# Weighing the values of two steps together in every second step of an attention and expert kernel

## The chip, the cores and the metric

The kernel runs on the 8 cores of one Trainium2 chip. Each core works alone on its part of the input; no data goes from core to core. The metric is device time in microseconds (us) of the slowest core. A core has engines that each work through their own list of instructions in order and meet at semaphores: TensorE (PE in the profile; PEld is its weight load), VectorE (DVE), ScalarE (ACT), GpSimd (POOL), and SyncE (SP), which here only issues DMAs.

## The reference, cut to what matters

```python
x = L0_attn_x                       # (4, 1024, 128)
xn = _layernorm(x, axis=-1)
x = x + _L0_attn_ref(xn, w_in, w_gate, b_gate, amplitudes, sharpness, offsets) \
      + _L0_ffn_ref(xn, w1, w2, router_w)

# attention: 16 heads of 8 channels, b = 4, s = 1024
k, v, q = jnp.split(x @ w_in, 3, axis=-1)
scores = jnp.einsum('bhqd,bhkd->bhqk', q, k) * scale
scores = scores + _tisa_bias(amplitudes, sharpness, offsets, s)[None]
weights = jax.nn.softmax(scores, axis=-1)
attn = jnp.einsum('bhqk,bhkd->bhqd', weights, v)
gated = out @ w_gate + b_gate
a, g = jnp.split(gated, 2, axis=-1)
return a * jax.nn.sigmoid(g)

# experts: 8, the best two of each token, silu(x w1) * (x w1') then w2
out = jnp.einsum('tei,ehi,te->th', y, w2, combine)
```

A core takes one half (512 queries, 4 tiles of 128) of one of the 4 sequences, with all 1024 keys.

## The kernel before, in words

After a prologue of some 30 us (layer norm, projections, router, bias table) one loop runs over `k in range(LAST)`. Its first 64 steps (`STEPS = H * QT`, 16 heads times 4) are written out for each engine separately, so each engine's order is fixed by the code. A head has four steps. In step k of the loop TensorE does, in this order:

- `scores(k)` (line 683): the scores of one tile of 128 queries against 1024 keys, two bf16 matmuls into PSUM banks 0 and 1. VectorE adds the bias to them and takes the row maxima (`add_max`, line 924); each bank has to be read before its next scores.
- `weigh(k - 12)` (line 723): the exponentials of one step (two tiles of 128 keys by 512 queries) times the values, fp32, with the array cut into four column tiles of 32. It waits for the exponential of that step (`s_e`) and, at the start of a head, for the copy of the head before (`s_ev`).
- `key_scores(k - 8)` (line 708): the same scores once more with keys on the partitions and the row maxima already subtracted, for two tiles of 128 keys, into banks 2 and 3. These must have been emptied of the step before.
- then, in some steps, the transposing of a head's maxima (lines 734 and 737, steps with k%4=2), a gate layer of an expert (lines 208 to 210, steps 11, 15, ... 39), an up layer (same lines, one step later), tiles of the down projection (line 269), and from step 47 the transposing of a head's output (line 751).

Of the two tiles of `key_scores` both go by ScalarE and GpSimd in steps with k%4=0, and in the others the first goes by VectorE (`add`, line 941), the second by ScalarE and GpSimd. ScalarE copies its tile out of PSUM (`move`, line 1064), and GpSimd adds the bias (line 597). ScalarE's order in its step k is: `keep_out` of a finished head (line 1046, k%4=3), `tanh` of an expert (line 242, k%4=0), `move` of the tiles of `key_scores(k - 8)`, `copy_max` (lines 1053 and 1057, k%4=2), and last `expo(k - 10)` (line 1071), the exponential of both tiles of a step at once, into one of six buffers `pT`, which must have been weighed before it is filled again. Line 503 is a DMA by SyncE that puts the maxima beside the queries.

After step 63 the drain follows, with its own list of weighs (`drain_weighs`), then the gate projection and the output.

The lists are made by code like this on every engine; the constants are:

```python
T_LAG, E_LAG, PV_LAG, MAX_AT = 8, 10, 12, 6
Z_BUF, PT_BUF, ST_BUF = 4, 6, 3
PATTERN = [(G_, G_), (V, G_), (V, G_), (V, G_)]
```

Of the kernel before, what the change touches and what calls it, by code (L numbers as in the profile page):

```python
# [21 lines left out]

def fused_layer(nc, x_q, x_k, w_in, w_gate, b_gate, bias_cols, head_mask, w1T, w2T, rT, out):
    _, QT, D = x_q.shape
    KT = x_k.shape[1]
    Q, S = QT * P, KT * P
    HC, _, NC = bias_cols.shape
    H = HEADS
    HCOL = head_mask.shape[2]
# [28 lines left out]
    with ExitStack() as ctx:  # L58
# [165 lines left out]
        def gate(pe, u):  # L224
            pe.wait_ge(s_wl, u // 2 + 1)
            pe.wait_ge(s_xl, 1)
            if unit_before(u) is not None:
                pe.wait_ge(s_gs, unit_before(u) + 1)
            elif unit_banks(u)[0] == 2:
                pe.wait_ge(s_vc, KT // 4)  # L230
            first_layer(unit_banks(u)[0], u // 2, slice(u % 2 * P, u % 2 * P + P), s_g)

        def up(pe, u):
            if unit_before(u) is not None:
                pe.wait_ge(s_y, unit_before(u) + 1)
            first_layer(unit_banks(u)[1], u // 2, slice(I + u % 2 * P, I + u % 2 * P + P), s_u)
# [75 lines left out]
        STEPS = H * QT  # L312
        T_LAG, E_LAG, PV_LAG, MAX_AT = 8, 10, 12, 6
# [91 lines left out]
        def is_step(k):  # L405
            return 0 <= k < STEPS
# [4 lines left out]
        def head_at(k, at):  # L411

            h, r = divmod(k - at, QT)
            return h if r == 0 and 0 <= h < H else None

        def drain_weighs(k):

            first = last = k - PV_LAG
            if k >= WEIGH_SOONER:
                last += 1  # L420
            if k > WEIGH_SOONER:
                first += 1
            return [i for i in range(first, last + 1) if is_step(i)] if k >= STEPS else []

        def units(at, k):
            return [u for u in range(UNITS) if at[u] == k]
# [5 lines left out]
        def turns(k):  # L432

            return sum(h * QT + MAX_AT <= k for h in range(H))

        def out_bank(h):

            return B_OUT if h < H - 1 else B_UP
# [8 lines left out]
        with nc.Block() as block:  # L447
# [168 lines left out]
            def _(pe):  # L616
# [57 lines left out]
                def scores(k):  # L674
                    h, t = divmod(k, QT)
                    if t == 0:
                        pe.wait_ge(s_rl[h % ROWS], rows_count(h))
                    for n in range(2):
                        if k:
                            pe.wait_ge(s_m, 2 * k + n - 1)  # L680
                        elif n == 1:
                            pe.wait_ge(s_vc, 1)
                        nc.tensor.matmul(ps[:, n, :], qs[0:KC, h % ROWS, t * P:(t + 1) * P],  # L683
                                         ks[0:KC, h % ROWS, n * 512:(n + 1) * 512],
                                         start=True, stop=True).then_inc(s_s, 1)

                def key_scores(k):
                    h, t = divmod(k, QT)
                    if t == 0:
                        if by_copy(h):  # L690
                            pe.wait_ge(s_mc, h + 1)
                        else:
                            pe.wait_ge(s_mr[h % ROWS], max_loads(h))
                        pe.wait_ge(s_one, ROWS)
                    if k == 0:
                        pe.wait_ge(s_vc, KT // 4)
                        pe.wait_ge(s_y, EARLY_PAIR[-1] + 1)
                    for n in range(2):
                        if k:
                            last = 2 * before(k) + n  # L700
                            if k == FOUR:
                                pe.wait_ge(s_m, 2 * STEPS - 1 + n)
                            elif adders[last] == V:
                                pe.wait_ge(s_da, by_vector[last])
                            else:
                                pe.wait_ge(s_mvd, moved[last])
                        kt = 2 * t + n
                        nc.tensor.matmul(ps[:, key_bank(k) + n, :], ks[0:MR.stop, h % ROWS, kt * P:(kt + 1) * P],  # L708
                                         qs[0:MR.stop, h % ROWS, :], start=True, stop=True).then_inc(s_t, 1)

                def weigh(k):
                    h, t = divmod(k, QT)
                    bank = out_bank(h)
                    if t == 0 and h:
                        if h < H - 1:
                            pe.wait_ge(s_ev, h)
                        else:
                            pe.wait_ge(s_an, H // HG - 1)
                    pe.wait_ge(s_e, k + 1)
                    for n in range(2):  # L720
                        kt = 2 * t + n
                        for j in range(QT):
                            mm = nc.tensor.matmul(ps[VC * j:VC * j + VC, bank, 0:P], vu[:, kt, h, :],  # L723
                                                  pT[:, k % PT_BUF, n, j * P:(j + 1) * P],
                                                  start=(kt == 0), stop=(kt == KT - 1), tile_position=(0, VC * j))
                    mm.then_inc(s_pv, 1)

                def turn_max(h, k):
                    pe.wait_ge(s_mp, SPLIT * (h + 1))
                    if gates(k):  # L730
                        pe.wait_ge(s_gs, gates(k))
                    if by_copy(h):
                        for t in range(QT):
                            mm = nc.tensor.matmul(ps[MR, B_MAX, t * P:(t + 1) * P], m2[:, :, t], ident_b[:, :],
                                                  start=True, stop=True, tile_position=(0, MR.start))
                    else:
                        mm = nc.tensor.matmul(ps[0:MPART * QT, B_MAX, 0:P], m2[:, :, :].rearrange("p n t -> p (n t)"),
                                              ident_b[:, :], start=True, stop=True, tile_position=(0, 0))
                    mm.then_inc(s_mt, 1)
# [14 lines left out]
                def gate_bias(c, n):  # L754

                    bank = (B_VALUE, B_SIGM)[c][n]
                    pe.wait_ge(s_late, 48)
                    pe.wait_ge(s_onef, 1)
                    if bank == B_MAX:
                        pe.wait_ge(s_mc, H)  # L760
                    elif bank >= key_bank(STEPS - 2):
                        pe.wait_ge(s_da, by_vector[-3])
                    else:
                        pe.wait_ge(s_da, by_vector[-1])
                    nc.tensor.matmul(ps[:, bank, 0:2 * D], ones_f[:, :], bg[:, c, :, :].rearrange("a t d -> a (t d)"),  # L765
                                     start=True, stop=False)


                for k in range(LAST):
                    if is_step(k):  # L770
                        scores(k)
                    if is_step(k - PV_LAG) and k < STEPS:
                        weigh(k - PV_LAG)
                    if is_step(k - T_LAG):
                        key_scores(k - T_LAG)
                    if (h := head_at(k, MAX_AT)) is not None:
                        turn_max(h, k)
                    for i in drain_weighs(k):
                        if i == STEPS - 2:
                            gate_bias(0, 0)  # L780
                        weigh(i)
                        if i == STEPS - 1:
                            gate_bias(1, 1)
                    for u in units(GATE_AT, k):
                        if turns(k):
                            pe.wait_ge(s_mc, turns(k))
                        gate(pe, u)
                    for u in units(UP_AT, k):
                        up(pe, u)
                    for e, tile in ((e, tile) for e in range(E) for tile in range(QT) if DOWN_AT[e][tile] == k):  # L790
                        down(pe, e, tile)
                    for h in (h for h in range(H) if TURN_AT[h] == k):
                        turn_out(h)
                        if h == H - 1:
                            gate_bias(1, 0)
                            gate_bias(0, 1)
# [354 lines left out]
```

## Time and profile before

| | |
|---|---|
| time, median of 3 runs | 192.0 us (191.94 to 192.96) |
| the profiled execution, its own time | 191.59 us |
| its span on the slowest core (core 7) | 189.8 us; the other cores 187.7 to 189.3 |
| mean granted TensorE clock | 0.98 to 0.99 of full speed on every core |
| busy: PE, DVE, ACT, POOL | 174.2, 166.1, 137.8, 128.4 us (92, 88, 73, 68% of the span) |
| matmuls of line 723 (`weigh`) | 1024 records, 41.0 us |
| exponentials, line 1071 | 64, 67.3 us, 1061 ns each |
| moves of line 1064 | 70, 39.7 us, 588 ns each |

The span goes from a core's first instruction to its last; the time of an execution is a little longer. A busy time is the union of an engine's instructions, so overlapping matmuls count once. Starts of matmuls are more exact than their ends, which are modelled; distances are therefore read from start to start. A note in square brackets behind a timeline row is the idle time of that engine before it, and what ended it.

### The profile page before, as it was taken

The numbers are of one execution on the slowest core, as the hardware profiler recorded it, in microseconds if no ns is written. First come the engines' busy times: TensorE is split into PE (matmuls) and PEld (weight loads), VectorE is DVE, ScalarE is ACT, GpSimd is POOL, SyncE is SP. The second block draws the span as 40 slices with busy tenths as digits, with TensorE's granted clock in tenths as the row PEclk, the third lists the DMA queues.
The fourth block names the chain that finished last, engine by engine and source line by source line (L and its number), as shares of the span: only waits on it lengthen the run. The fifth ranks groups of instructions, "written<-read, shape, count | busy, mean of one in ns | idle before, by whom it ended". The sixth has DMA issues, their size and how long they took to land.

```text
span 189.8 us, 4849 instructions; the slowest of 8 cores (187.7 to 189.8 us)
## 1 busy us (share of the span) xinstructions
PE 174.2 (92%) x1697; PEld 100.6 (53%) x1697; DVE 166.1 (88%) x459; ACT 137.8 (73%) x211; POOL 128.4 (68%) x141
## 2 busy tenths in 40 slices
PE   3979957998998999999999999999999999988993
PEld 3933934786853454555555456544544444434562
DVE  6899539899899999899989998999999999989823
ACT  4996542222238898879888988888889998998921
POOL 8428057594279969677985988698979998970000
PEclk9999995799999999999999999999999999999999
DMA  5699386929920606242433336170624510000001
GB/s 132 122 263 330 79 172 110 365 59 261 236 73 14 181 21 188 35 167 35 168 79 127 97 104 166 37 172 37 178 54 167 158 46 4 0 4 0 5 0 55
DMA packets 8074, 21.36 MB, mean 113 GB/s; under 512 B 1422, under 2 KB 3602, under 8 KB 7922
## 3 DMA queue, kind: packets, MB, share of 16 engines
q1 hardware_dynamic: 7474, 20.69, 39.8%
q10 hardware_dynamic: 576, 0.36, 1.1%
q8 instruction: 13, 0.21, 0.4%
q14 instruction: 11, 0.09, 0.2%
HBM read 18.95 MB, written 1.64 MB: 108 GB/s over the span
## 4 chain that ended last, share of the span: by engine, by line
PE 64%; DVE 20%; DMA 7%; issue 4%; ACT 2%; SPq 1%; ACTq 0%; DVEq 0%
PE ps L723 14%; PE ps L708 12%; PE ps L683 12%; DVE biased_s L924 9%; PE ps L269 8%; PE ps L208 4%; PE ps L209 4%; PE ps L210 4%; DMA bias<-bias_rel 3%; DVE z L941 3%; DMA x_keys<-x_k 3%; DVE xn L834 2%; PE ps L621 1%; PE ps L765 1%; DVE xT L839 1%
## 5 line engine op out<-in xcount | busy, mean ns | idle before, releaser
L597 POOL TENSOR_TENSOR z<-st,bias 128x512 f32<-128x512 f32 x70 | 88.6, 1287 | 16.7 <-ACT st L1064 16.5
L924 DVE CUSTOM_DVE_ANT_0 biased_s<-ps,bias 128x512 f32<-128x512 f32 x128 | 82.8, 686 | 7.7 <-PE ps L683 3.8
L1071 ACT ACTIVATE pT<-z 128x1024 f32<-128x1024 f32 x64 | 67.3, 1061 | 0.5 <-issue 0.2
L1064 ACT COPY st<-ps 128x512 f32<-128x512 f32 x70 | 39.7, 588 | 15.8 <-PE ps L708 14.6
L683 PE MATMUL ps<-ks,qs 72*128 72x512 bf16 x128 | 41.5, 390 | 5.2 <-DVE negmax L924 4.8
L723 PE MATMUL ps<-pT,vu 128*32 128x128 f32 x1024 | 41.0, 278 | 0.9 <-ACT oT L1046 0.9
L941 DVE TENSOR_TENSOR z<-ps,bias 128x512 f32<-128x512 f32 x58 | 38.7, 686 | 1.4 <-PE ps L708 1.2
L708 PE MATMUL ps<-qs,ks 98*128 98x512 bf16 x128 | 38.7, 384 | 1.1 <-DMA qs<-mT 0.7
L723 PEld LDWEIGHTS ps<-pT,vu 128*32 128x32 f32 x1024 | 24.3, 109 | 22.3 <-issue 19.8
L242 ACT ACTIVATE th<-ps 128x512 f32<-128x512 f32 x16 | 9.5, 596 | 17.7 <-PE ps L210 17.7
L683 PEld LDWEIGHTS ps<-ks,qs 72*128 72x128 bf16 x128 | 11.6, 100 | 20.2 <-DVE negmax L924 14.0
L269 PE MATMUL ps<-w2s,yu 128*128 128x128 f32 x128 | 19.1, 281 | 0.4 <-DVE weighted L277 0.4
L269 PEld LDWEIGHTS ps<-w2s,yu 128*128 128x128 f32 x128 | 17.3, 191 | 3.1 <-DVE yu L257 0.9
L208 PE MATMUL ps<-xh,w1h 128*128 128x512 f32 x32 | 18.2, 569 | 0.7 <-ACT qs L1053 0.7
L305 POOL TENSOR_TENSOR w1l<-bias,w1h 128x512 fp32r<-128x512 f32 x8 | 10.0, 1267 | 11.0 <-DVE comb L917 7.4
L708 PEld LDWEIGHTS ps<-qs,ks 98*128 98x128 bf16 x128 | 7.8, 98 | 14.4 <-issue 10.5
L209 PE MATMUL ps<-xl,w1h 128*128 128x512 f32 x32 | 13.4, 419 | 0.0
L210 PE MATMUL ps<-xh,w1l 128*128 128x512 f32 x32 | 13.3, 416 | 0.0
L629 PE MATMUL ps<-ident 128*128 128x128 f32 x60 | 9.8, 337 | 2.9 <-POOL ident L551 2.9
L249 DVE SCALAR_TENSOR_TENSOR gsig<-th,ps 128x512 f32<-128x512 f32 x16 | 11.0, 686 | 1.4 <-ACT th L242 1.3
L284 POOL TENSOR_TENSOR x_own<-x_own,weighted 128x512 f32<-128x512 f32 x8 | 10.3, 1284 | 2.6 <-DVE weighted L277 2.6
L257 DVE SCALAR_TENSOR_TENSOR yu<-gsig,ps 128x512 f32<-128x512 f32 x16 | 10.9, 682 | 0.3
(112 smaller groups left out, 166.0 us busy)
## 6 DMA issues: line engine op xcount, KB each, us to landing
bias<-bias_rel SPq DMA_DIRECT2D x15, 704.0 KB, 6.4
bias<-w1T SPq DMA_DIRECT2D x4, 512.0 KB, 8.5
ks<-k_parts SPq DMA_DIRECT2D x14, 144.0 KB
w2s<-w2T SPq DMA_DIRECT2D x1, 1024.0 KB, 11.8
qs<-q_parts SPq DMA_DIRECT2D x14, 72.0 KB
k_parts<-parts_k SPq DMA_DIRECT2D x1, 768.0 KB, 7.5
bias<-bias_rel SPq DMA_DIRECT2D x1, 512.0 KB, 6.1
q_parts<-parts_q SPq DMA_DIRECT2D x3, 128.0 KB, 7.1
```

The lines of the kernel that those rows point to most:

```text
L208: nc.tensor.matmul(ps[:, bank, :], w1h[:, e, cols], xh[:, :], start=True, stop=False)
L209: nc.tensor.matmul(ps[:, bank, :], w1h[:, e, cols], xl[:, :], start=False, stop=False)
L210: nc.tensor.matmul(ps[:, bank, :], w1l[:, e, cols], xh[:, :], start=False, stop=True).then_inc(done, 1)
L269: mm = nc.tensor.matmul(ps[:, B_FFN, t * P:(t + 1) * P], yu[:, (2 * e + i) % YU_BUF, t * P:(t + 1) * P], w2s[:, e, i, :], start=(i == 0), ...
L597: nc.gpsimd.tensor_tensor(z[:, k % Z_BUF, n, :], st[:, at % ST_BUF, :], bias[:, (k // QT) % BIAS_BUF, off:off + Q], ALU.add).then_inc(s_ga, 1)
L683: nc.tensor.matmul(ps[:, n, :], qs[0:KC, h % ROWS, t * P:(t + 1) * P], ks[0:KC, h % ROWS, n * 512:(n + 1) * 512], start=True, stop=True).t ...
L708: nc.tensor.matmul(ps[:, key_bank(k) + n, :], ks[0:MR.stop, h % ROWS, kt * P:(kt + 1) * P], qs[0:MR.stop, h % ROWS, :], start=True, stop=T ...
L723: mm = nc.tensor.matmul(ps[VC * j:VC * j + VC, bank, 0:P], vu[:, kt, h, :], pT[:, k % PT_BUF, n, j * P:(j + 1) * P], start=(kt == 0), stop ...
L924: nc.vector.tensor_tensor_reduce(biased_s[:, n, :], ps[:, n, :], bias[:, h % BIAS_BUF, off:off + 512], -1.0, HIGHEST, ALU.add, ALU.min, ne ...
L941: nc.vector.tensor_tensor(z[:, k % Z_BUF, n, :], ps[:, key_bank(k) + n, :], bias[:, h % BIAS_BUF, off:off + Q], ALU.add).then_inc(s_da, 1)
L1064: nc.scalar.copy(st[:, at % ST_BUF, :], ps[:, key_bank(i // 2) + i % 2, :]).then_inc(s_mvd, 1)
L1071: nc.scalar.activation(pT[:, k % PT_BUF, :, :], z[:, k % Z_BUF, :, :], ACT.Exp).then_inc(s_e, 1)
```

## The change

TensorE weighs two steps in each even loop step, and none in the odd ones. In step k (even) it weighs k - 12, as before, and k - 11, which stood in step k + 1. No instruction is added or taken away, and the lists of the other engines are the same.

```diff
                 for k in range(LAST):
                     if is_step(k):
                         scores(k)
-                    if is_step(k - PV_LAG) and k < STEPS:
+                    if k % 2 == 0 and is_step(k - PV_LAG) and k < STEPS:
                         weigh(k - PV_LAG)
+                        weigh(k - PV_LAG + 1)
                     if is_step(k - T_LAG):
                         key_scores(k - T_LAG)
                     if (h := head_at(k, MAX_AT)) is not None:
```

TensorE's list in loop steps 12 and 13, where expert layers run beside attention. L683 is `scores`, L723 `weigh`, L708 `key_scores`, L208 to L210 an up layer. Before:

```order
L683 MATMUL ps<-ks,qs 128x512 x2
L723 MATMUL ps<-pT,vu 32x128 x8
L708 MATMUL ps<-qs,ks 128x512 x2
L208 MATMUL ps<-xh,w1h 128x512
L209 MATMUL ps<-xl,w1h 128x512
L210 MATMUL ps<-xh,w1l 128x512
L683 MATMUL ps<-ks,qs 128x512 x2
L723 MATMUL ps<-pT,vu 32x128 x8
L708 MATMUL ps<-qs,ks 128x512 x2
```

and now:

```order
L683 MATMUL ps<-ks,qs 128x512 x2
L723 MATMUL ps<-pT,vu 32x128 x16
L708 MATMUL ps<-qs,ks 128x512 x2
L208 MATMUL ps<-xh,w1h 128x512
L209 MATMUL ps<-xl,w1h 128x512
L210 MATMUL ps<-xh,w1l 128x512
L683 MATMUL ps<-ks,qs 128x512 x2
L708 MATMUL ps<-qs,ks 128x512 x2
```

The eight matmuls of the second step's weigh now stand ahead of the first step's key scores and of the up layer.

TensorE's list in loop steps 54 and 55, after the experts, with what each instruction waits for (`exp_done` is the exponential's semaphore, `max_done` VectorE's maxima, `scores_moved` ScalarE's move, `out_kept` the copy of a head's output). L737 transposes maxima, L751 a head's output. Before:

```order
L683 MATMUL ps<-ks,qs 128x512 [waits max_done] x2
L723 MATMUL ps<-pT,vu 32x128 [waits exp_done]
L723 MATMUL ps<-pT,vu 32x128 x7
L708 MATMUL ps<-qs,ks 128x512 [waits bias_added_by_vector]
L708 MATMUL ps<-qs,ks 128x512 [waits scores_moved]
L737 MATMUL ps<-ident_b,m 8x128 [waits gate_sigmoid_done,max_split_step]
L751 MATMUL ps<-ident,oT 128x128 [waits out_kept]
L683 MATMUL ps<-ks,qs 128x512 [waits max_done] x2
L723 MATMUL ps<-pT,vu 32x128 [waits exp_done]
L723 MATMUL ps<-pT,vu 32x128 x7
L708 MATMUL ps<-qs,ks 128x512 [waits bias_added_by_vector]
L708 MATMUL ps<-qs,ks 128x512 [waits scores_moved]
```

and now:

```order
L683 MATMUL ps<-ks,qs 128x512 [waits max_done] x2
L723 MATMUL ps<-pT,vu 32x128 [waits exp_done]
L723 MATMUL ps<-pT,vu 32x128 x7
L723 MATMUL ps<-pT,vu 32x128 [waits exp_done]
L723 MATMUL ps<-pT,vu 32x128 x7
L708 MATMUL ps<-qs,ks 128x512 [waits bias_added_by_vector]
L708 MATMUL ps<-qs,ks 128x512 [waits scores_moved]
L737 MATMUL ps<-ident_b,m 8x128 [waits gate_sigmoid_done,max_split_step]
L751 MATMUL ps<-ident,oT 128x128 [waits out_kept]
L683 MATMUL ps<-ks,qs 128x512 [waits max_done] x2
L708 MATMUL ps<-qs,ks 128x512 [waits bias_added_by_vector]
L708 MATMUL ps<-qs,ks 128x512 [waits scores_moved]
```

The second wait for an exponential has moved from behind the key scores of step 54 to ahead of them.

## Rows read from the trace of the kernel before

**Rows 1.** The page's chain of work that ended last, by engine.

```profile
PE 64%; DVE 20%; DMA 7%; issue 4%; ACT 2%; SPq 1%; ACTq 0%; DVEq 0%
```

**Rows 2.** Busy time by stretch: PE, PEld, DVE, ACT, POOL; clock, DMA share, GB/s.

```profile
61.00:127.00 66.00, 65.62 (x716) 34.74 (x708) 62.30 (x168) 56.56 (x91) 53.72 (x57) 1.00 0.40 109
127.00:165.00 38.00, 36.91 (x433) 17.37 (x429) 36.74 (x107) 34.69 (x56) 34.53 (x37) 1.00 0.31 90
```

**Rows 3.** Timeline, TensorE, steps 16 and 17: start, length (us), engine, line.

```profile
69.89 0.60 PE L708 MATMUL ps<-qs,ks 98*128 98x512 bf16 x2
...
71.04 0.61 PE L683 MATMUL ps<-ks,qs 72*128 72x512 bf16 x2
71.58 0.64 PE L723 MATMUL ps<-pT,vu 128*32 128x128 f32 x16
72.15 0.60 PE L708 MATMUL ps<-qs,ks 98*128 98x512 bf16 x2
72.59 0.63 PE L683 MATMUL ps<-ks,qs 72*128 72x512 bf16 x2
```

**Rows 4.** Timeline, TensorE, step 9: scores and key scores with no weigh.

```profile
54.30 0.60 PE L683 MATMUL ps<-ks,qs 72*128 72x512 bf16 x2
...
54.73 0.59 PE L708 MATMUL ps<-qs,ks 98*128 98x512 bf16 x2
```

**Rows 5.** Timeline, TensorE, in the drain: two weighs in a row.

```profile
175.86 1.08 PE L723 MATMUL ps<-pT,vu 128*32 128x128 f32 x32
```

**Rows 6.** Timeline, steps 14 to 16: TensorE's key scores, then ScalarE.

```profile
65.21 0.61 PE L708 MATMUL ps<-qs,ks 98*128 98x512 bf16 x2
...
65.86 0.59 ACT L1064 COPY st<-ps 128x512 f32<-128x512 f32 x1
66.34 0.25 ACT L1057 CAST mT<-ps 8x128 bf16<-8x128 f32 x1
66.50 1.05 ACT L1071 ACTIVATE pT<-z 128x1024 f32<-128x1024 f32 x1
...
68.75 1.06 ACT L1071 ACTIVATE pT<-z 128x1024 f32<-128x1024 f32 x1
69.71 0.59 ACT L242 ACTIVATE th<-ps 128x512 f32<-128x512 f32 x1
```

**Rows 7.** Timeline, step 48: key scores, both moves, the exponential.

```profile
139.66 0.60 PE L708 MATMUL ps<-qs,ks 98*128 98x512 bf16 x2
...
140.09 1.07 ACT L1064 COPY st<-ps 128x512 f32<-128x512 f32 x2 [0.20 <-PE ps L708]
141.05 1.07 ACT L1071 ACTIVATE pT<-z 128x1024 f32<-128x1024 f32 x1
```

**Rows 8.** Timeline, drain: TensorE instructions that waited for ScalarE.

```profile
174.43 0.27 ACT L1046 COPY oT<-ps 128x128 f32<-128x128 f32 x1
...
174.75 0.38 PEld L723 LDWEIGHTS ps<-pT,vu 128*32 128x32 f32 x16 [1.24 <-ACT oT L1046]
...
181.86 0.27 ACT L1046 COPY oT<-ps 128x128 f32<-128x128 f32 x1 [0.82 <-PE ps L723]
...
182.34 0.14 PEld L751 LDWEIGHTS ps<-ident,oT 128*128 128x128 f32 x1 [0.33 <-ACT oT L1046]
```

**Rows 9.** Timeline, TensorE, the key scores of steps 42 and 62.

```profile
127.15 0.60 PE L708 MATMUL ps<-qs,ks 98*128 98x512 bf16 x2
...
165.34 0.60 PE L708 MATMUL ps<-qs,ks 98*128 98x512 bf16 x2
```

**Rows 10.** Timeline, TensorE, the key scores of steps 20 and 21.

```profile
78.41 0.60 PE L708 MATMUL ps<-qs,ks 98*128 98x512 bf16 x2
...
81.11 0.60 PE L708 MATMUL ps<-qs,ks 98*128 98x512 bf16 x2
```

**Rows 11.** Waits: who for whom; us in total, times, longest.

```profile
PEld ps L723 <- ACT pT L1071: 0.8, 2, 0.4
```

**Rows 12.** Busy time by stretch, the drain; columns as in rows 2.

```profile
171.00:189.00 18.00, 14.71 (x212) 9.26 (x210) 11.19 (x21) 10.55 (x16) 0.00 (x0) 1.00 0.05 16
```

## The prediction

> **What bounds the kernel now.** I read the chain of waits first, then busy time by stretch, then the timeline of single steps. The chain is mostly TensorE, with VectorE second [rows 1]. By stretch the reader sees two regimes [rows 2]. From 61 to 127 us, where the expert layers run beside attention, TensorE is busy 65.6 of 66 us, VectorE 62.3, ScalarE 56.6. From 127 to 165 us it is 36.9, 36.7 and 34.7 of 38: nobody has much room. So a gain on TensorE could be worth something in the first stretch, and a new wait anywhere costs in both.
>
> Three names for a loop step k on TensorE: S is `scores(k)`, W a `weigh`, T is `key_scores(k-8)`. ScalarE, in its own step k, moves the tiles of T out of PSUM (one or two copies) and then takes the exponential of step k-10. Steps go in fours, one head: ScalarE moves two tiles in a step with k%4=0, one in the others.
>
> **What the change saves on TensorE.** A W after an S starts 0.54 us behind it (71.04 to 71.58), and T starts 0.57 behind W [rows 3]; T after S without a W between starts 0.43 behind it [rows 4]. Two W together are 1.08 us long [rows 5], one is 0.64 [rows 3], so a second W adds 0.44, not 0.57. A pair of steps saves 0.13 + 0.11 = 0.24 us of TensorE. Loop steps 12 to 62 hold 26 pairs: 26 x 0.24 = 6.2 us, if TensorE were all that counted. The Trainium skill (TensorEngine Tiling, Key Properties) says that changing the tiling mode drains TensorE. W uses 32-column tiles, S and T full width, and the change halves these switches; that rule speaks for a gain, and the trace has it at 0.24 us a pair.
>
> **What the change adds.** It adds no instruction. But W(k-11), which now stands in step k, needs the exponential that ScalarE computes in its step k-1, behind the moves of T of step k-1. Before, every W used an exponential of ScalarE's step k-2, a whole step old; that is why TensorE waited for an exponential only twice, 0.8 us together [rows 11]. Behind the waiting W on TensorE stands T of step k, and ScalarE's next moves wait for that T. This closes a loop through two engines, once a pair:
>
> T (even) -> ScalarE: move, exp -> move of the odd step's T, exp -> W -> T (even, two steps on).
>
> Its length from rows. Pair from a k%4=2 step: T at 65.21, move at 65.86 (0.65), copy of the maxima 66.34 (0.48), exp 66.50 (0.16) [rows 6]. An exp holds ScalarE 0.96 until the next may start (68.75 to 69.71) [rows 6]. Then the kept output, 0.27 long [rows 8] with 0.1 of overlap as between the copies: 0.17. Sum to there 2.42. The odd step's T must have come by then: T to T of a full step is 2.26 (69.89 to 72.15) [rows 3], less W 0.57 and 0.11 is 1.58, plus 0.65 until its move is 2.23; it has. Then move 0.48, exp 1.06 to its end, 0.05 until TensorE starts (174.43+0.27 to 174.75) [rows 8], and W to T 0.57. Sum 2.42+0.48+1.06+0.05+0.57 = 4.58.
>
> Pair from a k%4=0 step: T at 139.66, two moves from 140.09 (0.43), exp 141.05 (0.96) [rows 7], 0.96 until the next; then 0.48+1.06+0.05+0.57. Sum 4.51. In three of these pairs (steps 20, 28, 36) a down projection and the up layer put the odd T late: 2.70 before (78.41 to 81.11) [rows 10], now 2.02, plus 0.65 is 2.67 instead of 2.35: 4.83.
>
> VectorE needs about 8.4 us a head with the experts and 7.4 without (busy share of rows 2 times 8.9 and 7.6 us a head, from T of steps 14, 42 and 62 at 65.21, 127.15 and 165.34 [rows 6, 9]); the new head takes at least 9.09. It will wait for TensorE, not the other way. GpSimd's adds feed an exponential two steps later and stay covered. The two-step slack of the pT buffers is kept: exp(k-10) needs W(k-16), which comes no later than in step k-4. The output of a head is complete one step earlier, so its copy, before held by TensorE, no longer waits: in the sum already.
>
> **The sum.** T of step 14 starts at 65.21 [rows 6], that of step 62 at 165.34 [rows 9]: 100.13 us for 24 pairs, 4.17 a pair. After: 12 x 4.58 + 9 x 4.51 + 3 x 4.83 = 110.04 us, so +9.9. Steps 12 to 14 get the same 0.41 a pair, twice (the first W that waits, and the first pair): +0.8. Step 63 loses its W and the drain begins up to 0.6 earlier: -0.6. Together +10.1 us. The profiled execution took 191.6 us with a span of 189.8, so 201.7; on the median of the runs, 192.0, it is 202.1. Most of it falls after 127 us: there a head took 7.6 us and now takes 9.1, five heads, about +7; before 127 us it took 8.9 and now 9.2 on average.
>
> Two terms are not shown directly. The handshake from an exponential's end to a waiting W: 0.05 from one row; the other ScalarE-to-TensorE wait in the drain shows 0.21 (181.86+0.27 to 182.34) [rows 8]. I take 0.05, the nearer case, since it is the same W. With 0.21 it is 25 x 0.16 = 4 us more, 206. From below: if ScalarE had room enough that only the latency behind the odd T counted, a pair would be TensorE's own way from even to odd T, plus 0.65+0.48+1.06+0.05+0.57 = 2.81. The first is 1.58 with a gate or up layer, some 0.1 more beside down tiles, and without the experts about 1.1 (0.44 from T to S [rows 3], 0.43 to T, 0.2 for a small transpose). So 4.5 for the 14 pairs with experts, 0.3 more in three of them, and 4.0 for the ten after: 103.9 us, +3.8, in all about 195.6.
>
> The Trainium skill (TensorE: Matmul & The Clock Gate, Step-by-step) says TensorE pulls weight loads ahead of matmuls in flight. If the second W's first load ran during the wait, about 0.1 a pair, 2.6 us in all, would be saved. In this trace the weight load of the waiting W started at 174.75, only after the kept output [rows 8], so I give it nothing.
>
> **Rivals.**
> 1. Faster: the exponential comes in time and only the cheaper order counts. For it: 0.24 us a pair, and TensorE full in the first stretch. Against it: the second W would stand at 0.54+0.44 = 0.98 behind S, and with the 0.44 from T to S before it 1.42 us behind the odd T (some 0.7 more with a gate layer between), where the exponential ends after 2.19. VectorE's idle time caps the gain: 3.7+1.3 us in rows 2. That gives 187. It decides from the point where odd T to exp end is below 1.42. Chance 0.04.
> 2. A short wait only: the new wait is paid, but ScalarE does not queue behind its own even exponential: 195.6, as above. Against it: right after a shorter odd step, ScalarE's program has the even exponential ahead of the odd move, strictly in order. Chance 0.14.
> 3. Gain and loss cancel: with experts the new head is only 3% longer than the old; if the second stretch were carried by VectorE after all, the time would be 191 to 193. Against it: VectorE has 1.7 us of room in a head of 9.1. Chance 0.04.
> 4. The clock falls as TensorE idles more. For it: after 127 us its work fills about 75% of a head. Against it: in the drain it was busy 14.7 of 18 us at full granted clock [rows 12]. At half clock W and T in the loop cost up to 0.6 more a pair in the ten late pairs: 208. Chance 0.06.
>
> The change does what it says: no weigh is lost, as steps 12 to 62 cover all 52 before the drain.
>
> **How the numbers follow.** The forecast, ScalarE and TensorE in one loop, 202, gets 0.72. Likeliest time 202.2. Range 196 to 207: its low end lies at rival 2, its high end is the 0.21 handshake and 1 us; it leaves out rivals 1, 3 and 4, half of rival 2, and little more of the first. About 0.5% can be told from no change here. Slower: 0.72+0.14+0.06 = 0.92. Same 0.04 (rival 3), faster 0.04 (rival 1).
>
> **What would show it.** In the changed profile: waits of L723 on the exponential (L1071) in nearly every pair, some 25 of them, 0.3 to 1.3 us each; ScalarE between two even T working without a gap from the first move to the second exponential, then idle about 1 us, ended by L708 (20 to 25 us in all); after 127 us a head of four steps at 9.1 us, and with experts 9.1 to 9.4; VectorE waiting for L683 or L708, its busy share down to about 82%; granted clock 1.00. S to T without W at 0.43, and 1.08 for two W where nothing waits. Wrong if L723 hardly waits for L1071, if heads after 127 us stay under 8.3 us, or if GpSimd or a DMA ends the waits.

## The result, and the profile after

The changed kernel takes 204.72 us (median of 4 runs, 203.86 to 205.74), the kernel before beside it 192.48 us (median of 4, 191.94 to 193.35). The ratio is 1.0633 with a 95% interval of 1.0565 to 1.0702: slower, by 12.2 us. The forecast said 202.2 us, with 196 to 207 as its range, so the kind of result and the range hold, and the likeliest value is 2.5 us short. The profiled execution took 204.81 us; its slowest core, core 7, spans 203.0 us (before 189.8), the others 199.3 to 202.7. In some executions, whatever the kernel, cores of one die or of both run some 10% longer at a lower granted clock; such executions are left out of the ratios, and such cores out of the stage times below.

The page of the profile after, parts 1, 2 and 4: busy time, the granted clock in 40 slices, and the chain that ended last.

```profile
PE 177.6 (87%) x1697; PEld 102.6 (51%) x1697; DVE 166.6 (82%) x459; ACT 134.3 (66%) x211; POOL 128.8 (63%) x141
...
PEclk9999999999999999999999999999999999969978
...
PE 49%; DVE 21%; ACT 12%; issue 9%; DMA 6%; SPq 1%; ACTq 0%; DVEq 0%
```

The number of instructions has not changed. In the chain, TensorE has gone from 64% to 49% and ScalarE from 2% to 12% [rows 1]: a second engine is now part of what sets the end. The clock row holds a surprise for later: it is full over the whole loop and low only in slices 36, 39 and 40, in the drain.

The waits of core 7 after: who for whom; us in total, times, longest.

```profile
ACT st L1065 <- PE ps L708: 32.5, 33, 1.6
...
PEld ps L723 <- ACT pT L1072: 12.6, 29, 1.0
```

TensorE's weigh now waits for an exponential 29 times, 12.6 us together; before it was twice, 0.8 us [rows 11]. The moves of ScalarE in turn wait 32.5 us for the key scores of TensorE. Each engine waits for the other, as in a loop.

The timeline after, core 7, steps 50 to 52 (a turn of the loop, from one even step's key scores to the next): start, length in us, engine, line, and in brackets the idle time and what ended it.

```profile
148.32 0.60 PE L708 MATMUL ps<-qs,ks 98*128 98x512 bf16 x2
...
148.96 0.58 ACT L1065 COPY st<-ps 128x512 f32<-128x512 f32 x1 [1.27 <-PE ps L708]
149.44 0.25 ACT L1058 CAST mT<-ps 8x128 bf16<-8x128 f32 x1
...
149.60 1.05 ACT L1072 ACTIVATE pT<-z 128x1024 f32<-128x1024 f32 x1
149.60 0.60 PE L708 MATMUL ps<-qs,ks 98*128 98x512 bf16 x2
...
150.56 0.24 ACT L1047 COPY oT<-ps 128x128 f32<-128x128 f32 x1
150.70 0.57 ACT L1065 COPY st<-ps 128x512 f32<-128x512 f32 x1
...
151.18 1.05 ACT L1072 ACTIVATE pT<-z 128x1024 f32<-128x1024 f32 x1
...
151.27 0.65 PE L723 MATMUL ps<-pT,vu 128*32 128x128 f32 x16
...
152.28 0.64 PE L723 MATMUL ps<-pT,vu 128*32 128x128 f32 x16 [0.36 <-ACT pT L1072]
...
152.86 0.61 PE L708 MATMUL ps<-qs,ks 98*128 98x512 bf16 x2
...
153.29 1.07 ACT L1065 COPY st<-ps 128x512 f32<-128x512 f32 x2 [1.06 <-PE ps L708]
```

Read ScalarE's rows from top to bottom: move at 148.96, copy of the maxima, exponential, kept output, the odd step's move, the second exponential, which ends at 151.18 + 1.05 = 152.23. It has no idle time inside the chain. The odd step's key scores started at 149.60; with the 0.64 us that the even step's needed until their move (148.32 to 148.96) they could have been moved at 150.24, and ScalarE came at 150.70: they don't count. The second weigh starts 0.05 after the exponential has ended, the key scores 0.58 later, and the loop closes 4.54 us after it began. The next turn, from step 52, ends at 157.38: 9.06 us for the four steps.

The key scores of steps 14, 42, 62 and 64 after, and below them those of step 64 before (timeline, TensorE, core 7 of each; where a row says x1, its window ended before the second of the two matmuls):

```profile
65.10 0.39 PE L708 MATMUL ps<-qs,ks 98*128 98x512 bf16 x1
...
130.01 0.39 PE L708 MATMUL ps<-qs,ks 98*128 98x512 bf16 x1
...
175.49 0.61 PE L708 MATMUL ps<-qs,ks 98*128 98x512 bf16 x2
...
178.63 1.03 PE L708 MATMUL ps<-qs,ks 98*128 98x512 bf16 x2 [1.35 <-DMA qs<-mT]
```

```profile
168.47 0.60 PE L708 MATMUL ps<-qs,ks 98*128 98x512 bf16 x2 [0.72 <-DMA qs<-mT]
```

From such rows comes the table on which everything below rests. Its stages run from one key scores' start to another's, on cores whose granted clock was full in that stage; the last runs from the key scores of step 71 to the end of the span and is given for all cores.

| stage (steps), us | 11–14 | 14–42 | 42–62 | 62–64 | 71–end |
|---|---|---|---|---|---|
| before | 6.11 | 61.93 | 38.20 | 3.1 | 11.6 |
| after | 7.33 | 64.93 | 45.50 | 3.1 | 11.6, on 5 of 8 cores 13.1–13.2 |
| forecast for after | 6.9 | 64.6 | 45.5 | 2.5 | 11.6 |

The span of core 7 grew by 13.2 us. Steps 14 to 62 took 165.34 − 65.21 = 100.13 us [rows 6, 9] and take 175.49 − 65.10 = 110.39: +10.26. The steps from 11 to 14 add 1.22. Up to step 11, core 7 gained 1.33 us (key scores of step 11 at 59.10 before, 57.77 after), by the clock: from 20 to 40 us it was 0.83 before and 1.00 after. Steps 62 to 64 add nothing. The drain behind step 64 adds the last 3.0 us, half of it in steps 64 to 66 (3.90 us instead of 2.39) and half in the last stage (13.2 instead of 11.6), and that is clock. Busy time by stretch after, core 7, the late loop and then the drain; columns as in rows 2:

```profile
131.00:178.00 47.00, 39.50 (x437) 17.92 (x435) 38.36 (x110) 35.17 (x60) 35.88 (x37) 1.00 0.20 62
...
176.00:180.00 4.00, 2.65 (x16) 0.91 (x19) 3.86 (x11) 3.86 (x7) 2.71 (x3) 0.83 0.02 5
180.00:184.00 4.00, 4.00 (x58) 1.81 (x49) 2.91 (x5) 1.83 (x3) 0.20 (x1) 0.74 0.00 0
...
192.00:196.00 4.00, 4.00 (x46) 2.63 (x46) 0.55 (x2) 1.16 (x3) 0.00 (x0) 0.96 0.00 0
196.00:200.00 4.00, 3.85 (x21) 3.66 (x19) 1.32 (x4) 0.94 (x3) 0.00 (x0) 0.61 0.00 0
```

In the late loop TensorE is busy 39.5 of 47 us at full clock. In the drain, the key scores at 178.63 are 1.03 us long where 0.60 is usual, and the 16 gate matmuls at the end take 3.08 instead of 2.02:

```profile
196.77 3.08 PE L813 MATMUL ps<-wg,attnT 128*128 128x128 f32 x16
```

That is the lower of the two levels, 1.2 GHz. It was lowered in stretches in which TensorE had just been busy 2.65 of 4 us, with a pause of 1.35 for a DMA, but also behind one in which it was busy all the time. Core 6, which kept the full clock at the end, spans 199.3 us.

### The profile page after: what moved, and what is told of

It reads as the page before. It is cut to its first block, busy times and chain, and to the rows that moved or that the text cites. A ratio compares the mean times of both kernels' runs of the same rounds, so it can differ in the third digit from the quotient of the medians.

```text
span 203.0 us, 4849 instructions; the slowest of 8 cores (199.3 to 203.0 us)
## 1 busy us (share of the span) xinstructions
PE 177.6 (87%) x1697; PEld 102.6 (51%) x1697; DVE 166.6 (82%) x459; ACT 134.3 (66%) x211; POOL 128.8 (63%) x141
## 4 chain that ended last, share of the span: by engine, by line
PE 49%; DVE 21%; ACT 12%; issue 9%; DMA 6%; SPq 1%; ACTq 0%; DVEq 0%
PE ps L723 14%; DVE biased_s L925 9%; PE ps L708 9%; ACT pT L1072 7%; PE ps L683 6%; PE ps L269 6%; DMA x_keys<-x_k 3%; PE ps L208 3%; PE ps L210 3%; PE ps L209 3%; ACT st L1065 3%; DVE z L942 3%; DMA bias<-bias_rel 2%; DVE xn L835 2%; DVE weighted L277 1%
## 5 line engine op out<-in xcount | busy, mean ns | idle before, releaser
L925 DVE CUSTOM_DVE_ANT_0 biased_s<-ps,bias 128x512 f32<-128x512 f32 x128 | 82.9, 685 | 13.9 <-PE ps L683 11.5
L1065 ACT COPY st<-ps 128x512 f32<-128x512 f32 x70 | 39.4, 584 | 32.5 <-PE ps L708 32.5
L683 PE MATMUL ps<-ks,qs 72*128 72x512 bf16 x128 | 42.5, 383 | 8.0 <-DVE negmax L925 5.2
L723 PE MATMUL ps<-pT,vu 128*32 128x128 f32 x1024 | 40.4, 281 | 5.4 <-ACT pT L1072 4.4
L708 PE MATMUL ps<-qs,ks 98*128 98x512 bf16 x128 | 40.1, 390 | 2.2 <-DMA qs<-mT 1.4
L723 PEld LDWEIGHTS ps<-pT,vu 128*32 128x32 f32 x1024 | 25.0, 110 | 21.5 <-ACT pT L1072 12.6
L683 PEld LDWEIGHTS ps<-ks,qs 72*128 72x128 bf16 x128 | 11.9, 98 | 27.3 <-DVE negmax L925 18.4
L708 PEld LDWEIGHTS ps<-qs,ks 98*128 98x128 bf16 x128 | 9.8, 98 | 18.9 <-issue 6.1
L208 PE MATMUL ps<-xh,w1h 128*128 128x512 f32 x32 | 16.8, 526 | 0.7 <-ACT qs L1054 0.7
L210 PE MATMUL ps<-xh,w1l 128*128 128x512 f32 x32 | 12.6, 393 | 0.0
L209 PE MATMUL ps<-xl,w1h 128*128 128x512 f32 x32 | 12.5, 391 | 0.0
L284 POOL TENSOR_TENSOR x_own<-x_own,weighted 128x512 f32<-128x512 f32 x8 | 10.3, 1284 | 3.0 <-DVE weighted L277 3.0
```

The source lines that it names most:

```text
L208: nc.tensor.matmul(ps[:, bank, :], w1h[:, e, cols], xh[:, :], start=True, stop=False)
L209: nc.tensor.matmul(ps[:, bank, :], w1h[:, e, cols], xl[:, :], start=False, stop=False)
L210: nc.tensor.matmul(ps[:, bank, :], w1l[:, e, cols], xh[:, :], start=False, stop=True).then_inc(done, 1)
L925: nc.vector.tensor_tensor_reduce(biased_s[:, n, :], ps[:, n, :], bias[:, h % BIAS_BUF, off:off + 512], -1.0, HIGHEST, ALU.add, ALU.min, ne ...
L1065: nc.scalar.copy(st[:, at % ST_BUF, :], ps[:, key_bank(i // 2) + i % 2, :]).then_inc(s_mvd, 1)
```

## The experiments

The theory from here on: a weigh that is one step younger puts ScalarE's queue (move, exponential, move, exponential) and TensorE's queue in one loop. Rivals: the weighs standing together cost by themselves; ScalarE's order of work, not the age, is at fault; the granted clock. Three kernels undo one part of the change each, one leaves it out after step 42, one has the wait in every step, and one is a control on the kernel before; four more ask about the clock at the end. Where nothing else is said, a diff is against the changed kernel.

**Pairs in the odd steps.** The weighs still stand together, but none is younger than before: the pair stands in the step in which the younger weigh stood before.

```diff
-                    if k % 2 == 0 and is_step(k - PV_LAG) and k < STEPS:
+                    if k % 2 == 1 and is_step(k - PV_LAG - 1) and k < STEPS:
+                        weigh(k - PV_LAG - 1)
                         weigh(k - PV_LAG)
-                        weigh(k - PV_LAG + 1)
```

> The same 26 pairs of weighs, but in odd loop steps: weigh(k-13) and weigh(k-12) in step k odd, so that the second weigh of a pair uses an exponential that is a whole ScalarE step old, as in the kernel before. Theory 'loop' (the second weigh waits for an exponential that stands behind the odd step's move on ScalarE, and the next key scores wait behind it): the wait is gone, at most 2 us of L723 waiting for L1071 are left, a head of four steps takes 7.6 us after the experts and 8.5 to 8.9 with them, time 187 to 193 us. Rival 'bunching' (two weighs in a row ahead of the key scores starve VectorE and ScalarE, whatever the age of the exponential): about 9 us a head as in the changed kernel, 200 us or more. Cheaper order (0.24 us less TensorE a pair): if TensorE sets the pace with the experts, up to 3.5 us under before.

It took 196.26 us (7 runs) against 191.64: a ratio of 1.0234, 1.0207 to 1.0261. Over half of the loss is gone, but the time is not back, and there is no gain. Core 1, whose last stage took 11.6 us, shows where the time goes. Its timeline in the late stretch, TensorE and VectorE:

```profile
141.59 0.69 DVE L942 TENSOR_TENSOR z<-ps,bias 128x512 f32<-128x512 f32 x1 [0.59 <-PE ps L708]
...
142.34 0.20 PEld L708 LDWEIGHTS ps<-qs,ks 98*128 98x128 bf16 x2 [0.52 <-DVE z L942]
...
143.87 0.81 PEld L723 LDWEIGHTS ps<-pT,vu 128*32 128x32 f32 x32 [0.23 <-issue]
143.88 1.08 PE L723 MATMUL ps<-pT,vu 128*32 128x128 f32 x32
```

Two weighs take 1.08 us and no longer wait for ScalarE. But in the step with the pair, VectorE waits 0.59 us for key scores that come late behind it; in the step without, TensorE is early and waits 0.52 us until VectorE has emptied the bank. Over the whole span of core 1 these two waits grow from 1.0 to 4.6 us (VectorE) and from 1.4 to 7.4 us (TensorE's weight loads). So steps 42 to 62 take 39.97 us instead of 38.20, steps 14 to 42 take 62.17 instead of 61.93, and steps 62 to 64 take 3.8 instead of 3.1, while the first stage is 0.4 shorter. Nothing of the time saved by switching less reaches the time. Of the 4.6 us over the kernel before, 2.3 are in these stages; the rest is the clock in the drain, where 5 of 8 cores took 13.1 to 14.6 us for the last stage instead of 11.6. With it the expectation's upper end, 193, was missed by 3 us.

**The exponential ahead of the moves.** TensorE's order stays as changed; ScalarE takes the exponential of its step before it moves that step's tiles.

```diff
+                    if is_step(k - E_LAG):
+                        expo(k - E_LAG)
                     for i in tiles_of(k - T_LAG, G_):
                         move(i)
                     if (h := head_at(k, MAX_AT)) is not None and k >= T_LAG:
                         copy_max(h)
-                    if is_step(k - E_LAG):
-                        expo(k - E_LAG)
```

> TensorE's list as in the changed kernel; ScalarE takes the exponential of a step ahead of the moves of that step, not behind them. Theory 'loop': the way from an even step's key scores to the second weigh shrinks from 4.5 us (moves, exp, odd move, exp, weigh) to 0.43+0.96+1.06+0.05+0.57 = 3.07 us, shorter than TensorE's own 3.8 to 4.4 us a pair, so the wait goes and the time falls to 188 to 194 us. If only the latency behind the odd key scores counted and not ScalarE's queue, the same. Rival 'bunching': stays at 200 us or more.

200.79 us, ratio 1.0496 (1.0464 to 1.0529). The loop did what was expected: steps 14 to 62 take 102.8 us on the cores with full clock instead of 110.4, and cores 0 and 6 span 191.7 and 192.4 us. The time was missed, because on five cores the clock fell behind step 62. Core 7, busy time by stretch (columns as in rows 2):

```profile
140.00:160.00 20.00, 18.19 (x215) 8.76 (x213) 19.15 (x57) 16.60 (x28) 17.34 (x20) 1.00 0.34 97
160.00:175.00 15.00, 12.22 (x143) 5.13 (x141) 13.49 (x38) 12.46 (x21) 12.66 (x14) 0.92 0.01 1
175.00:190.00 15.00, 15.00 (x210) 7.86 (x206) 9.29 (x16) 9.50 (x13) 0.00 (x0) 0.84 0.01 2
```

That core spans 199.0 us. On it TensorE waits for an exponential 6 times, 2.4 us in all, instead of 29 times. So the wait needs both: the young weigh, and the moves ahead of the exponential.

**A wait in every step.** Each step keeps its one weigh, but all are one step younger: the wait without the bunching, twice as often. The copy and the transposing of a head's output are placed by the same constant and move one step earlier with it.

```diff
-        T_LAG, E_LAG, PV_LAG, MAX_AT = 8, 10, 12, 6
+        T_LAG, E_LAG, PV_LAG, MAX_AT = 8, 10, 11, 6
...
-                    if k % 2 == 0 and is_step(k - PV_LAG) and k < STEPS:
+                    if is_step(k - PV_LAG) and k < STEPS:
                         weigh(k - PV_LAG)
-                        weigh(k - PV_LAG + 1)
```

> The kernel before with PV_LAG 11: one weigh a step, but each uses the exponential of ScalarE's previous step. Theory 'loop': now every step closes the loop, 0.65+0.48+1.06+0.05+0.57 = 2.81 us a step (3.07 where two tiles are moved), 11.5 us a head of four steps with and without experts, so about +21 us in the 5.25 heads after the experts and +21 in the 7.75 with them: 230 to 236 us. If the experts' work on TensorE hid the wait, 211 to 216 us. If the age of the exponential did not matter, 192.

256.36 us, ratio 1.3388 (1.3343 to 1.3433). The direction is right and the size missed by more than 20 us. First the timeline of core 0 at full clock, then its busy time by stretch:

```profile
160.89 0.60 PE L708 MATMUL ps<-qs,ks 98*128 98x512 bf16 x2
...
163.13 0.64 PE L723 MATMUL ps<-pT,vu 128*32 128x128 f32 x16 [0.75 <-ACT pT L1071]
163.71 0.60 PE L708 MATMUL ps<-qs,ks 98*128 98x512 bf16 x2
...
166.76 0.60 PE L708 MATMUL ps<-qs,ks 98*128 98x512 bf16 x2
...
160.00:180.00 20.00, 13.40 (x155) 6.62 (x155) 13.23 (x37) 11.67 (x20) 12.11 (x13) 1.00 0.24 87
180.00:200.00 20.00, 16.44 (x118) 6.70 (x122) 10.50 (x31) 9.82 (x15) 10.00 (x12) 0.50 0.14 48
200.00:220.00 20.00, 16.54 (x117) 5.84 (x109) 9.87 (x28) 8.88 (x14) 8.64 (x9) 0.50 0.00 0
```

A step is 2.8 and 3.05 to 3.1 us long here in turn, 11.77 us a head, where 11.5 was worked out: the step with the copy of the maxima was undersized. From 180 to 231 us TensorE then runs at half clock, although it is busy 16.4 of 20 us, and a step takes 3.7 to 3.9 us. Before the clock fell, TensorE had been busy 13.4 of 20 us; in the stretches in which before and the changed kernel keep it, 36.9 of 38 [rows 2] and 39.5 of 47. What the loop alone costs is in the steps at full clock: 12 heads of 11.77 us are 141 us for steps 14 to 62, where before takes 100, and steps 11 to 14 add 2.6. These 44 us stand beside the +42 of the expectation, and would give 236 us. The other 21 of the 65 us are put down to the clock; no kernel here has this loop at full clock to the end.

**The control: the kernel before with the exponential first.** The edit is that of the second experiment, made on the kernel before.

> Control for the second run: the kernel before with ScalarE's exponential ahead of its moves. Every theory expects no more than 1.5 us either way, since no weigh waits for an exponential there; a move comes up to 1 us later where ScalarE is behind, which could hold key scores back and cost 1 to 3 us.

202.38 us, ratio 1.0627 (1.0568 to 1.0685), where 1.5 us, at most 3, were expected: this expectation fell. On cores 0 and 6 (full clock in the loop, spans 191.5 and 191.6) some 3 us are lost, 2.4 of them in steps 42 to 62. Core 0:

```profile
144.83 1.06 ACT L1071 ACTIVATE pT<-z 128x1024 f32<-128x1024 f32 x1 [2.46 <-DVE z L941]
...
146.42 0.39 PE L708 MATMUL ps<-qs,ks 98*128 98x512 bf16 x1 [1.39 <-ACT st L1064]
```

With the exponential first, ScalarE stands still for 2.46 us until VectorE has added the bias, the move behind it is late, and TensorE waits 1.39 us for that move's bank. On other cores the clock fell in the same stretch; core 4, at 0.71 from 140 to 160 us and 0.84 from 160 to 180, spans 200.4 us, 9 more than core 0; 7.6 of these fall in steps 42 to 66, the rest before step 11. So the second experiment's order is no free repair, and its time can't be read without this one. Read beside it, the two differ in the pairs alone: steps 11 to 62 take 109.8 us with the pairs and 109.3 without them (core 0 of each). With the exponential ahead of the moves the change costs 0.4 us there, where it costs 11.5 with the moves ahead.

**The second weigh on old data.** The order of TensorE is exactly that of the changed kernel, ScalarE's too, but the second weigh of a pair reads, and waits for, the exponentials of the first.

```diff
-                def weigh(k):
+                def weigh(k, source=None):
+                    source = k if source is None else source
...
-                    pe.wait_ge(s_e, k + 1)
+                    pe.wait_ge(s_e, source + 1)
...
-                                                  pT[:, k % PT_BUF, n, j * P:(j + 1) * P],
+                                                  pT[:, source % PT_BUF, n, j * P:(j + 1) * P],
...
                         weigh(k - PV_LAG)
-                        weigh(k - PV_LAG + 1)
+                        weigh(k - PV_LAG + 1, k - PV_LAG)
```

> The changed kernel, every list as it is, except that the second weigh of a pair reads the exponentials of the first weigh's step and waits for those alone; the values of the odd steps' exponentials are thus not weighed. It takes the new wait away and nothing else. Theory 'loop': the key scores of steps 14 and 62 come closer by 8 us or more (110.4 us apart in the changed kernel, 100.1 before), some 101.5 to 103 us apart as in the two runs that moved the exponential out of the way; time 191 to 197 us, the upper part if TensorE's clock falls in the drain. Rival 'bunching': 108 us or more apart, 202 us or more.

197.81 us, ratio 1.0282 (1.0234 to 1.033). The stages at full clock are 6.97, 63.27 and 39.44 us. This splits the loss of steps 11 to 62, 1.22 + 3.00 + 7.30 = 11.5 us. The wait for the young exponential costs what this kernel is faster than the changed one: 0.36 + 1.66 + 6.06 = 8.1 us. The pair's position costs what is left against the kernel before: 0.86 + 1.34 + 1.24 = 3.4 us. Without the wait the change is still a loss. The second experiment breaks the loop on ScalarE instead and comes to the same stages (6.97, 63.27 and 39.5 us). The two costs are not two terms of the changed kernel's pace: there the loop sets the length of 20 of the 24 turns from step 14 to 62, and the 3.4 us show only once it is gone. The output of this kernel leaves out the odd steps' values.

**Pairs until step 42 only.** The late steps get back their single weighs.

```diff
-                    if k % 2 == 0 and is_step(k - PV_LAG) and k < STEPS:
+                    if is_step(k - PV_LAG) and k < STEPS and (k % 2 == 0 or k >= 44):
                         weigh(k - PV_LAG)
-                        weigh(k - PV_LAG + 1)
+                        if k < 44:
+                            weigh(k - PV_LAG + 1)
```

> Pairs in steps 12 to 42 only, single weighs after. By the prediction's loop terms: +1.2 us up to step 14, +2.6 to step 42 (64.6 instead of 61.9 us), nothing after: the key scores of steps 42 and 62 stay 38.2 us apart; time 195.5 us. If the loss grows with TensorE's load instead of with ScalarE's freedom (most of it in the first stretch), 199 us or more. If TensorE's clock in the drain falls only after a long slow stretch, the clock stays full here.

196.43 us against 192.11, ratio 1.0228 (1.0189 to 1.0266). The stages are 7.33, 64.93 and 37.87 us, +3.9 over before together, and the median is +4.3. So two thirds of the changed kernel's loss lie behind step 42, where no expert layers fill the loop, and they are gone when the pairs are: 7.6 us in steps 42 to 62. The expectation of 195.5 us was 0.9 short. The last stage is 11.6 us on 7 of 8 cores here.

**Spare work in the drain.** Two kernels fill the place where TensorE waits for the last maxima with spare transposes (10 at step 64, 7 at step 68): the changed kernel, and the one with pairs in odd steps.

```diff
+                    if k == STEPS:
+                        pe.wait_ge(s_mc, H - 1)
+                        warm_up(10, B_MAX)
...
+                    if k == STEPS + 4:
+                        warm_up(7, B_MAX)
```

> The changed kernel with 10 spare transposes on TensorE while it waits for the maxima's DMA ahead of the key scores of step 64, and 7 while it waits for the output copy ahead of the weigh of step 68. They cost nothing if they fit the idle 1.3 and 0.9 us. Theory 'drain clock' (1.5 to 3 us of the changed kernel's time are TensorE at 1.2 GHz in the drain, which follows such gaps): the granted clock stays full from step 64 on in the cores that fell there, time 202 to 203.5 us. If the fall at the very end comes whatever is done here, the slowest core still loses 1.5 us: 203.5. If the clock has nothing to do with it: 204.7, as the changed kernel.

204.35 us, ratio 1.0631 (1.0595 to 1.0667). Steps 64 to 66 take 2.39 us on all 8 cores, where the changed kernel needs 3.3 and 3.9 on two. With one profile of each, that the filling cures this first low stretch is likely and not shown. The second is there as before: the last stage takes 13.1 to 13.2 us on 4 of 8 cores. The slowest core sets the time; nothing is gained over 1.0633, and the 202 to 203.5 us expected did not come.

> Pairs in odd steps, as in the first run (196.3 us), with the same spare transposes in the drain. That run's cores with full clock to the end spanned 189 to 191 us, the others up to 194.5. Theory 'drain clock': 192 to 194 us. Else 196.

196.22 us, ratio 1.0221 (1.019 to 1.0251), as without the spare work (1.0234). Five of 8 cores were slow in the last stage, and the transposes cost 0.28 us in steps 62 to 64. This expectation fell too.

**The kernel before, its drain only later.** Is it the changed loop that lowers the clock at the end, or the moment at which the end comes? Spare transposes at step 64 shift the drain of the kernel before, by 1.3 us with 20 of them and by 2.7 us with 33; its loop is untouched. The diff, against the kernel before, is that of the larger shift.

```diff
+                    if k == STEPS:
+                        pe.wait_ge(s_mc, H - 1)
+                        warm_up(33, B_MAX)
```

> The kernel before, with 20 spare transposes on TensorE ahead of the key scores of step 64; some seven of them fit its wait for the DMA of the maxima, so the drain comes about 1.5 us later. Theory 'moment' (the granted clock falls in the last stage when the same work meets another moment of the clock's control, whatever the loop before it was): the stage from the key scores of step 71 to the end, 11.6 us on every core of the kernel before, takes 13 us or more on some cores, as on most cores of the changed kernel, and the time rises by 3 us. Theory 'history' (it needs the changed loop's waits before it): the stage stays 11.6 us on all cores and the time rises by 1.5 us.

> As the run before with 33 transposes: the drain about 3 us later. 'Moment': the last stage is longer on some cores, perhaps not the same ones, time 195 to 198 us. 'History': 11.6 us on all cores, time 195 us.

Six cores of each of the two profiles kept the full clock through the loop, and these are read. Shifted by 1.3 us, all six take 11.6 us for the last stage. Shifted by 2.7 us, three take 11.6, and three take 13.1, 14.4 and 14.7. The spans of all six executions of each kernel agree: of the cores that kept the full clock through the loop, none of 28 spans more than 192.2 us with the first shift, and 17 of 36 span 193.5 to 196.0 us with the second. Core 7 of the latter, at the end:

```profile
175.00:180.00 5.00, 4.10 (x83) 2.09 (x75) 3.87 (x7) 4.97 (x7) 0.00 (x0) 1.00 0.02 5
180.00:185.00 5.00, 5.00 (x82) 2.91 (x75) 2.20 (x5) 3.02 (x5) 0.00 (x0) 0.99 0.00 0
185.00:190.00 5.00, 5.00 (x22) 4.25 (x21) 0.72 (x2) 0.76 (x2) 0.00 (x0) 0.50 0.02 3
```

The only execution in which all eight cores were such took 197.76 us, against 191.3 to 191.9 of the kernel before: 2.7 us of shift and some 3 us of clock. So the lower clock at the end needs neither the pairs nor the wait. Whether the later end does it, or the spare transposes that make it later, these two runs can't tell apart. Nor is it settled why some cores meet it and others don't: with the same program and the same stage times up to there, half of the cores kept the full clock. In the profile with the larger shift, the three that lost it began their last stage latest (at 180.1 us or later, the others at 179.3 or earlier); in the changed kernel core 0 began it at 189.6 us and kept the clock, and core 2 began it at 189.1 and lost it.

## Why the prediction came out as it did

The loop, from which the forecast is made, is shown; two smaller terms and the clock were missed. That the time lies within the range is in part luck: the upper end had been priced with the 0.21 us handshake, which did not occur, and what used that room is the clock in the drain.

- **The loop.** Right in mechanism, and in size but for four turns. The turns measure 4.54 us (148.32 to 152.86) and 4.52 (152.86 to 157.38) where 4.58 and 4.51 were worked out; steps 14 to 62 are +10.3 against +9.9. The 0.05 us from an exponential's end to the weigh held, and rival 2, in which ScalarE's queue does not count, is out: the odd key scores could have been moved 0.46 us earlier. The handshake of 0.21 is out too. The three turns that begin in steps 20, 28 and 36 take 4.82 or 4.83 (4.83 said). Undersized were those that begin in steps 22, 30, 38 and 46: 4.73 instead of 4.58. The first three carry the 0.3 us by which steps 14 to 42 were missed. In these turns it is not the loop that sets the length. In the one from step 22 the second exponential ends 3.92 us after the even key scores, as in the turn from step 14, but TensorE comes to the pair only at 3.72 us, from an up layer and two scores (3.14 in the turn from step 14). Its two weighs are 1.08 us long without a wait, so the turn is TensorE's own way there. The turn from step 46 has the same 3.72 us, with a wait of 0.50 us for VectorE's maxima in them.
- **The place of the loss.** Right: 7.3 of 10.3 us lie behind step 42, a late head takes 9.06 us (9.1 said), and the partial undo shows it (a ratio of 1.0228 with pairs until step 42 only).
- **The signs.** 29 waits of L723 for the exponential (25 said) and VectorE at 82% busy came as said. ScalarE's idle time ended by L708 was undersized: 32.5 us (14.6 before) where 20 to 25 was said. The forecast took about 1 us a turn; the two turns shown have 1.27 and 1.06.
- **The first steps.** Term too small: +0.8 said, +1.22 measured. It was priced as two pairs of the mean loss of 0.41. Step 11 to 12 grew by 0.55 us (2.27 to 2.82: a second weigh is added and none taken off yet), and steps 12 to 14 from 3.84 to the loop's 4.51, because this pair had been shorter than the mean pair of 4.17.
- **The drain.** The −0.6 us was wrong. TensorE's way was shortened, but the key scores of step 64 wait for the DMA of the maxima, 3.14 us behind those of step 62 after and 3.13 before. The wait at that DMA grew from 0.72 to 1.35 us and took the whole gain.
- **The clock.** "Granted clock 1.00" held in the loop and failed in the drain. Rival 4 had the right suspicion in the wrong place: it expected the fall in the late steps. In the drain it costs 3.0 us on core 7, and this with the terms above is the difference between 10.1 forecast and 13.2 of span (0.3 + 0.4 + 0.6 + 3.0, less the 1.3 us by which core 7 had been slow at its start before). The argument from rows 12, full clock at 14.7 busy of 18 us, was no ground: the drain has the same work after, and the clock fell all the same.
- **Rival 1 and the price of switching.** The 0.24 us a pair exists on TensorE (two weighs in a row are 1.08 us long in the pairs of the first experiment too), but nothing of it reaches the time, even where no weigh waits: pairs in odd steps, and pairs on old data, are 2.3% and 2.8% slower. Rival 1 would have given 187 us once the wait is gone. What it lacked is the price of uneven steps, 3.4 us in steps 11 to 62 by the kernel on old data.

## What to carry to other kernels

Moving a consumer one step earlier is not free because its input "is nearly ready". Count the age of the input in steps of the producer's queue, and where the age falls to one step, write down the loop through both queues and add it up from rows: here that gave 4.54 us to within 0.04. Putting like work together to save switches makes steps uneven: here, where an engine has to empty a bank before it is filled again, both engines waited more, and nothing was gained. Whether more banks would change that was not tried. And in a program on 8 cores read the granted clock of each core in each stage before a residue of 2 us is given to any mechanism.

## What the runs showed of the hardware

- TensorE's clock stayed at its lower level for 51 us (180 to 231 us, core 0) while the engine was busy 16.4 of 20 us, in the kernel that waits in every step; its pauses ahead of a weigh in the rows read there were 0.57 and 0.70 us. The Trainium skill (TensorE: Matmul & The Clock Gate, Part 1: The HAM clock gate) says that the clock is set by how busy the engine has been recently, and that the point at which it changes varies from run to run. The trace agrees with the first: before the fall the engine was busy 13.4 of 20 us. In this kernel a loop full of short waits was enough to lose the clock for long.
- The drain of the kernel before took 11.6 us in its last stage on all 8 cores, on six of six when it came 1.3 us later, and on three of six when it came 2.7 us later behind 33 spare transposes; the other three took 13.1 to 14.7. The price is 1.5 to 3 us on the slowest core.
- Taking the exponential ahead of the moves cost the kernel before 3 us by its waits and, on the core that lost most, 7.6 us by the clock in steps 42 to 66: the second price was the larger.
